# Turning the next batch's x2 behind the ternary stage's half and last pieces

**Profile.** The page is one execution under the profiler, slowest core; times in us unless marked ns, Lnnn a source line. Parts: engine busy times, 40 slices in busy tenths (PEclk is TensorE's granted clock), DMA queues, the critical chain, the costliest instruction groups (busy, mean ns, idle before and its releaser), DMA issues.

```text
span 388.2 us, 8000 instructions
## 1 busy us (share of the span) xinstructions
PE 361.9 (93%) x2544; PEld 326.6 (84%) x2544; DVE 300.4 (77%) x760; ACT 209.3 (54%) x472; POOL 128.9 (33%) x216
## 2 busy tenths in 40 slices
PE   7999989999899999999999879999999999999890
PEld 7999989999878867777777769999999999999780
DVE  6999999999983685985453467898989898986751
ACT  6676587667654334464344414655656474746451
POOL 4001147446416700031410378161717140311111
PEclk9999999999999999999999999999999999999997
DMA  7899521102234548333521222111111100000000
GB/s 230 308 308 254 152 81 47 37 29 71 89 91 135 203 152 249 117 104 102 162 67 44 68 83 70 40 41 43 43 40 54 31 28 2 29 1 29 1 30 27
DMA packets 28569, 35.81 MB, mean 92 GB/s; under 512 B 3696, under 2 KB 25712, under 8 KB 28272
## 3 DMA queue, kind: packets, MB, share of 16 engines
q1 hardware_dynamic: 19408, 21.52, 18.2%
q0 software_dynamic: 3072, 8.39, 6.8%
q10 hardware_dynamic: 6048, 5.38, 4.1%
HBM read 22.83 MB, written 12.45 MB: 91 GB/s over the span
## 4 chain that ended last, share of the span: by engine, by line
PE 40%; DVE 39%; issue 10%; ACT 5%; POOL 3%; DMA 1%; DVEq 0%; ACTq 0%; POOLq 0%
PE bank L423 14%; PE bank L602 9%; PE bank L623 8%; DVE st L1197 4%; DVE arena L1259 3%; DVE arena L1282 2%; PE bank L801 2%; PE bank L612 2%; ACT arena L1108 2%; POOL arena L1896 2%; PE bank L582 2%; DVE arena L1287 2%; PE bank L437 2%; DVE arena L1265 1%; DVE arena L1257 1%
## 5 line engine op out<-in xcount | busy, mean ns | idle before, releaser
L1817 POOL TENSOR_TENSOR ve<-mv,eps 128x2 f32<-128x2 f32 x32 | 8.5, 265 | 162.4 <-DVE mv L1201 109.0
L877 ACT ACTIVATE arena<-bank 128x256 f32<-128x256 f32 (+1 forms) x110 | 40.5, 409 | 27.6 <-PE bank L623 23.8
L602 PE MATMUL bank<-gu,arena 128*128 x156 | 52.6, 460 | 0.0
L882 ACT ACTIVATE arena<-arena,nm,rs 128x256 f32<-128x256 f32 x48 | 26.2, 596 | 35.7 <-POOL nm L1825 35.5
L1896 POOL DMA_INDIRECT arena<-yg,ypos x32 | 31.7, 991 | 33.0 <-DMA yg<-arena 24.6
L623 PE MATMUL bank<-dn,arena 96*128 x156 | 40.8, 384 | 1.4 <-DVE arena L1467 1.2
L1858 POOL DMA_INDIRECT xg<-x,pos x32 | 35.1, 1098 | 15.3 <-issue 7.3
L1467 DVE COPY arena<-bank 96x256 f32<-96x256 f32 x39 | 16.3, 419 | 29.6 <-PE bank L612 29.4
L623 PEld LDWEIGHTS bank<-dn,arena 96*128 96x128 f32 x156 | 28.6, 190 | 10.6 <-issue 3.0
L423 PE MATMUL bank<-arena 128*128 128x256 f32 (+2 forms) x192 | 32.6, 310 | 4.8 <-ACT arena L877 2.3
L423 PE MATMUL bank<-x_hi,w1q 128*128 128x256 f32 x128 | 34.8, 296 | 0.1
(11 more groups left out here) (287 smaller groups left out, 1145.0 us busy)
## 6 DMA issues: line engine op xcount, KB each, us to landing
arena<-xg SPq DMA_DIRECT2D x39, 128.0 KB, 2.1
yg<-arena ACTq DMA_DIRECT2D x39, 128.0 KB, 1.7
arena<-in_xT SPq DMA_DIRECT2D x8, 256.0 KB, 5.5
x<-in_x SPq DMA_DIRECT2D x8, 256.0 KB, 4.3
out<-arena SPq DMA_DIRECT2D x8, 256.0 KB, 2.2
gu<-in_w_gate SPq DMA_DIRECT2D x1, 1408.0 KB, 9.6
gu<-in_w_up SPq DMA_DIRECT2D x1, 1408.0 KB, 13.6
dn<-in_w_down SPq DMA_DIRECT2D x11, 128.0 KB, 5.9
```

The lines of the kernel that those rows point to most:

```text
L602: last = pe.matmul(bank[BANK_GU[i % 2]][:, 0:2 * F], xtT[:, i % 2, chunk(k)], w[:, :, k, :, bass.ds(e, 1), :], start=k == 0, stop=k == KC - 1)
L877: return act.activation(dst, src, ACT.Copy)
L882: last = act.activation(dst[:, t, :], src[:, t, :], ACT.Identity, bias=nm[:, i, t:t + 1], scale=rs[:, i, t:t + 1])
```

**Old kernel.**

| | before |
|---|---|
| time, median of 3 | 390.84 us (390.01 to 390.86) |
| the profiled execution: its own time, its span | 390.02 us, 388.2 us |
| granted TensorE clock, mean of the span | 0.994 of full speed |
| PE busy (matmuls) | 361.9 us, 93% |
| PEld busy (weight loads) | 326.6 us, 84% |
| DVE busy | 300.4 us, 77% |
| ACT busy | 209.3 us, 54% |
| POOL busy | 128.9 us, 33% |
| chain that ended last | PE 40%, DVE 39%, issue 10%, ACT 5%, POOL 3% |

**Computes.**

```python
def _L1_attn_ref(hidden_states, ...):        # 16 heads of 16
    qp = jax.nn.elu(q) + 1.0
    kp = jax.nn.elu(k) + 1.0
    kv = jnp.einsum('bhsd,bhse->bhde', kp, v)
    z = jnp.einsum('bhsd,bhd->bhs', qp, kp.sum(axis=2))[..., None]
    attn = jnp.einsum('bhsd,bhde->bhse', qp, kv) / (z + EPS)
    ...
    return out @ o_w.T + o_b

def _L1_ffn_ref(x, w1, w2, w3):              # hidden size 704, weights -1, 0, 1
    x1 = _bitlinear(x, w1)
    x2 = _bitlinear(x, w2)
    hidden = jax.nn.sigmoid(x1) * x2
    return _bitlinear(hidden, w3)

x = _layernorm(x + _L0_attn_ref(x, ...))     # x1 in the kernel
x = _layernorm(x + _L0_ffn_ref(x, ...))      # x2
x = _layernorm(x + _L1_attn_ref(x, ...))     # x3
x = _layernorm(x + _L1_ffn_ref(x, ...))      # x4, stored
```

**Patch.** In slots 1 to 6, TensorE turns x2 of the next batch after the half and last pieces of the ternary stage (before: ahead of them); ScalarE makes x2's high part after their two tanhs, and VectorE makes its low part after their gates and low parts, ahead of the attention residual. In slot 7, which turns no x2, TensorE does the half piece ahead of the attention's output product (before: behind it). Slot 0 stays as it was, and no instruction is added or taken away.

```diff
@@ -850,13 +850,14 @@
                     ternary_out(b, 0)
                 else:
                     filler(bank[6], WARM_C[1])
+                if s:
+                    ternary(b, HALF_PIECE)
                 if s == B - 1:
                     attention_out(s)
-                elif s:
+                if s:
+                    ternary(b, LAST_PIECE)
+                if 0 < s < B - 1:
                     turn_x2(s + 1)
-                if s:
-                    ternary(b, HALF_PIECE)
-                    ternary(b, LAST_PIECE)
                 if s < B - 1:
                     attention_out(s)
                 if s:
@@ -1169,11 +1170,12 @@
                     copy_anT(s)
                 if ffn:
                     f_high(s - 1, 1)
+                if ffn:
+                    tanh_half(s - 1, HALF_PIECE)
+                    tanh_half(s - 1, LAST_PIECE)
                 if 1 <= s < B - 1:
                     x2_high(s + 1)
                 if ffn:
-                    tanh_half(s - 1, HALF_PIECE)
-                    tanh_half(s - 1, LAST_PIECE)
                     f_high(s - 1, HALF_PIECE)
                     f_high(s - 1, LAST_PIECE)
                 if s == 0:
@@ -1785,8 +1787,6 @@
                     f_low(s - 1, 1)
                 if s == 0:
                     combined(1)
-                if 1 <= s < B - 1:
-                    x2_low(s + 1)
                 if s == B - 1:
                     attention_residual(s)
                     statistics(2, x3[s % 2], s + 1)
@@ -1795,6 +1795,8 @@
                     gate_times(s - 1, LAST_PIECE)
                     f_low(s - 1, HALF_PIECE)
                     f_low(s - 1, LAST_PIECE)
+                if 1 <= s < B - 1:
+                    x2_low(s + 1)
                 if s < B - 1:
                     attention_residual(s)
                     statistics(2, x3[s % 2], s + 1)
```

**Predicted.** A path alternating between TensorE and VectorE was taken to bound attention slots through the residual's start. Splits 0.43 us earlier, low part 0.69 added: residual about 0.3 later, six slots +1.8 us, 392.6 us predicted, range 391.0 to 393.9.

**After the run.** About level: a run takes 0.29% more time than it did.

The changed kernel takes 391.23 us (median of 29 runs, 391.01 to 392.70) against 390.09 us for the kernel before (median of 29 runs, 389.92 to 391.14): 1.14 us more, a ratio of 1.0029 with a 95% interval of 1.0022 to 1.0035. It is slower, by less than half a per cent. The profiled execution took 391.62 us, its span is 389.8 us, and the granted TensorE clock was 0.993, as before (0.994).

The account below looks back on a forecast made before the run.

Parts of the forecast that it names:

- a wait of TensorE: Turning of x2 on TensorE: it waited 0.53 us for the attention result's low part; the change was to remove this.
- the splits come earlier: High parts of the half and last pieces on ScalarE: begin at about 287.55 us against 287.98, 0.43 earlier.
- the gate that the forecast named as the condition: Second pieces' gate, all the half piece needs: begins at 284.06, takes 0.69; pieces start near 284.85 instead of 286.12.
- the moved low part: x2's low part on VectorE, formerly in a 0.65 us idle gap, now delays the residual by about 0.3 us.
- TensorE's saved half a microsecond: TensorE's half a microsecond is spent waiting for the attention residual before the next keys.
- the term for the low part: Making x2's low part on VectorE ahead of the residual, charged at 0.69 us.
- the band within 0.3%: Outcome of a time within 0.3% of the kernel before, chance 0.21; slower by over 0.3% had 0.70.
- the moment at which the residual can begin: Start of the attention residual on VectorE, 289.24 us in the slot shown, claimed to set the slot's period.
- the wait off the path: Last attention slot: the half piece fills a wait that does not set the end; no time was counted for it.

**Why the forecast had the direction right and the size too large.**

**The main cause.** The change traded a wait of TensorE for work on the path through VectorE. The splits are the high parts (ScalarE) and low parts (VectorE) of the ternary stage's half and last pieces, and the keys' gate is the VectorE instruction that makes the next slot's keys. From the splits' low parts to that gate VectorE runs without a gap, and TensorE waits for the gate. x2's low part had lain in an idle gap of VectorE, and the change put it between the splits' low parts and the attention residual. Shrinking it to 16 of 256 columns took 0.50 us from each slot of the changed kernel (19.06 to 18.56 us; 388.19 us in all) and nothing from the kernel before (18.89 both times; 389.92 us). Without that cost the changed kernel is 1.9 us faster than the kernel before; with it, 1.14 us slower. The whole account of a slot is this: ScalarE's and VectorE's new order alone costs 1.08 us (19.97 against 18.89 us), TensorE's new order takes 0.91 of it back, and 0.17 is left.

**Right: TensorE's wait goes, and the splits come earlier.** The forecast said that the pieces no longer wait for the turning, begin at 284.85, and that 1.44 us of matmuls, 0.63 of turning and 0.60 for x2's high part follow, which puts the splits at 287.55, 0.43 us earlier. In the two traces, aligned at the turning of the attention result, the pieces begin at 284.82 and the splits at 287.59, 0.39 earlier. The beginning fits although the gate that the forecast named as the condition ends at 284.75 by its rows: in the trace TensorE has no wait ahead of the pieces, and its own eight matmuls of the output product fill the time up to them. With TensorE's order of before, and the other two engines' order as changed, the kernel took 396.97 us and the slot 19.97 us, so TensorE's part of the change is worth 0.91 us a slot.

**Right: the moved low part more than eats that up.** It now comes ahead of the residual in the chain of waits, and the residual begins later. The forecast also had TensorE's saved half a microsecond spent on waiting for the residual; it waits 0.22 us for that and 0.23 us for the norm of x3.

**Wrong: the size, in the term for the low part and in the rounding behind it.** The forecast charged the low part with its profiled duration, 0.69 us. It cost 0.60: that is the distance from its start to the residual's, since the residual does not read it and starts before its profiled end. The forecast's own sum gave a residual 0.26 us later; it was then rounded up to 0.3, which no row supports, and times six gave 1.8 us. The aligned trace has 0.19, the average slot 0.17, and six slots 1.04 us; the medians differ by 1.14. With start-to-start distances, read after the result, the sum is -0.39, +0.60 and about -0.02 for the splits' low parts: +0.19. Small errors weigh much here, because the forecast was the difference of two nearly equal terms. At 0.29% the loss also fell just inside the band within 0.3%, to which the forecast gave 0.21, and not beyond it, which had 0.70.

The Trainium skill (Perfetto Trace Analysis, "Per-engine timelines", DVE / Act Engine Instruction) says that the profile shows an instruction up to the acknowledgement of its last write, and that the next one may begin its reads when execution ends, before that acknowledgement. By that rule an independent follower can start before its forerunner's profiled end; the trace agrees, with 0.60 from start to start beside 0.68 of duration.

**Also too large, on the absolute scale:** the forecast started from 390.84 us, the median of three runs; over 29 runs the kernel before has 390.09 us. So of the 1.37 us between the forecast of 392.6 us and the measured 391.23, 0.75 lie in the start and the rest in the slots.

**What of the list counts.** The forecast spoke of the moment at which the residual can begin as what sets the period. That is too narrow. Putting the residual ahead of the low part starts it 0.61 us sooner behind the splits' low parts, and the slot got only 0.12 us shorter (18.94 us; 390.61 us in all). VectorE's whole list from there to the keys' gate sets the period, and its order changed that by no more than the 0.12.

**The high part's place costs about as much as the low part's.** ScalarE made x2's high part between the last tanh and the splits. Put behind the splits, it ran beside work of VectorE, and the slot fell from 19.06 to 18.57 us: 388.54 us, 1.35 us under the kernel before, with a ratio of 0.9960 (0.9948 to 0.9972). So turning x2 behind the pieces pays on TensorE; what undid it was where its two parts went on the other two engines. With the residual ahead of the low part as well, the slot took 18.51 us and the time, 388.56 us, did not move: there the residual waits for TensorE's output product.

**Slot 7.** The half piece moved ahead of the attention's output product there. That product had waited 0.59 us for the low part of the attention result, and the half piece's four matmuls fill this wait. The forecast called the wait off the path; the chain before runs over it, but filling it costs nothing either way. The residuals of slots 6 and 7 lie 16.82 us apart before and 16.81 after: nothing, as forecast. This rests on the two traces; it was not run alone.

**What to carry to other kernels.**

Where several engines each take a list in order, a reordering is three changes, one for each list, and each must be priced on its own list: ask for every moved instruction whether it leaves a gap and enters a stretch that is full. x2's low part cost nothing in a gap of VectorE and about its whole start-to-start time, 0.60 us, in a full stretch. Sum such a stretch by distances from start to start, not by durations, and don't round up the difference of two nearly equal terms: what is left after 0.4 gained and 0.6 lost is small, and an error in it is multiplied by the number of slots.

**What the runs showed of the hardware.**

On VectorE the residual instruction (128x512 float32, 0.68 us) was followed after 0.71 us by statistics that read its result, and after 0.60 us by x2's low part, which does not. The same statistics instruction also started 0.60 us behind the low part, whose result it does not read. Putting that independent instruction between the two took 0.12 us off the list in each slot. The Trainium skill (VectorE: DVE Perf Modes, "The DRAIN you can't avoid") has that a semaphore between chained copies costs nothing extra; here the step with a wait on the forerunner's result took 0.11 us more than the one without, and the measurement decides for this kernel.
